# Three rearrangements in a macaron layer: one DMA queue, one set of transposes, one block of matmuls

**Profile.** The page is one execution under the profiler, slowest core; times in us unless marked ns, Lnnn a source line. Parts: engine busy times, 40 slices in busy tenths (PEclk is TensorE's granted clock), DMA queues, the critical chain, the costliest instruction groups (busy, mean ns, idle before and its releaser), DMA issues.

```text
span 8857.9 us, 50136 instructions; the slowest of 8 cores (8749.2 to 8857.9 us)
## 1 busy us (share of the span) xinstructions
PE 3531.8 (40%) x15884; PEld 1570.2 (18%) x15884; DVE 2658.4 (30%) x2722; ACT 1360.5 (15%) x1961; POOL 714.6 (8%) x596
## 2 busy tenths in 40 slices
PE   0000464234363555333362545343463535332464
PEld 0000221221121212221121212121121212121121
DVE  1222202573312112474303122364302132375302
ACT  2310110221010201121110201121110201021110
POOL 0000100001010101000010101000110101000110
PEclk9999888667787888667797878676797878766797
DMA  9897243302323243402233242401233232501243
GB/s 221 279 220 161 81 117 87 67 0 76 83 90 119 89 114 91 80 1 62 85 101 114 89 111 90 91 1 57 80 110 114 86 105 87 104 0 48 78 118 98
DMA packets 1008142, 842.26 MB, mean 95 GB/s; under 512 B 637968, under 2 KB 900112, under 8 KB 988176
## 3 DMA queue, kind: packets, MB, share of 16 engines
q1 hardware_dynamic: 969744, 620.94, 27.5%
q0 software_dynamic: 12800, 100.67, 3.9%
q10 hardware_dynamic: 25344, 117.45, 3.4%
HBM read 536.89 MB, written 167.77 MB: 80 GB/s over the span
## 4 chain that ended last, share of the span: by engine, by line
PE 33%; DVE 24%; DMA 21%; ACT 9%; SPq 6%; issue 5%; another core or an unknown queue 1%; DVEq 0%; ACTq 0%; POOL 0%; POOLq 0%
PE psA L533 11%; PE psA L540 10%; DMA dslab<-scr_dT 9%; PE psA L635 7%; SPq L60 5%; PE psA L781 4%; DVE s2v L574 3%; ACT gate_w L549 3%; DMA scr_hq<-hqb 3%; ACT u_w L552 3%; DVE hqi L602 2%; DVE hqb L605 2%; SPq L61 1%; DVE xkb L762 1%; DMA uslab<-scr_uT 1%
## 5 line engine op out<-in xcount | busy, mean ns | idle before, releaser
L635 PE MATMUL psA<-dslab,hqT 128*128 128x512 bf16 x4096 | 1092.3, 420 | 1943.2 <-DMA dslab<-scr_dT 1941.6
L533 PE MATMUL psA<-gslab,xqT 128*128 128x512 bf16 x4096 | 1009.5, 391 | 1531.2 <-DMA uslab<-scr_uT 882.7
L558 POOL TENSOR_TENSOR hbuf<-gate_w,u_w 128x512 f16<-128x512 f32 x512 | 648.0, 1266 | 6679.3 <-ACT u_w L552 6679.3
L540 PE MATMUL psA<-uslab,xqT 128*128 128x512 bf16 x4096 | 978.5, 382 | 0.0
L635 PEld LDWEIGHTS psA<-dslab,hqT 128*128 128x128 bf16 x4096 | 402.7, 105 | 2632.1 <-issue 2330.2
L533 PEld LDWEIGHTS psA<-gslab,xqT 128*128 128x128 bf16 x4096 | 380.4, 99 | 2133.5 <-issue 1762.3
L574 DVE TENSOR_REDUCE s2v<-hbuf 128x4 f32<-128x16384 f16 x16 | 275.5, 17217 | 1286.7 <-POOL hbuf L558 1286.7
L647 DVE SCALAR_TENSOR_TENSOR xres<-psA,dsc,xres 128x1024 f32<-128x1024 f32 x64 | 77.7, 1277 | 1913.9 <-PE psA L635 1913.9
L549 ACT ACTIVATE gate_w<-psA,gsc 128x512 f32<-128x512 f32 x512 | 352.9, 689 | 1764.0 <-PE psA L540 1763.8
L540 PEld LDWEIGHTS psA<-uslab,xqT 128*128 128x128 bf16 x4096 | 404.8, 99 | 498.3 <-issue 27.0
L781 PE MATMUL psA<-xkb,wkT 128*128 128x256 bf16 x1024 | 167.4, 342 | 766.2 <-DVE xkb L764 454.4
(11 more groups left out here) (216 smaller groups left out, 3240.0 us busy)
## 6 DMA issues: line engine op xcount, KB each, us to landing
gslab<-scr_gT SPq DMA_DIRECT2D x128, 1024.0 KB, 5.5
uslab<-scr_uT SPq DMA_DIRECT2D x128, 1024.0 KB, 8.0
dslab<-scr_dT SPq DMA_DIRECT2D x512, 256.0 KB, 3.0
scr_hq<-hqb ACTq DMA_DIRECT2D x64, 1024.0 KB, 3.9
wbat<-Wd POOLq DMA_DIRECT2D x8, 2048.0 KB, 65.1
xres<-x SPq DMA_DIRECT2D x4, 4096.0 KB, 13.5
mbat<-Wd SPq DMA_DIRECT2D x8, 2048.0 KB, 10.5
mbat<-Wg SPq DMA_DIRECT2D x8, 2048.0 KB, 22.2
```

The costliest lines, as they stand in the source:

```text
L533: inst = nc.tensor.matmul(psum(bk_g, IW), ap2(xqT[alt], ct * TTILE + sub * P, P), ap2(gslab[sb_], ct * IW, IW), start=(ct == 0), stop=(ct ...
L540: inst = nc.tensor.matmul(psum(bk_u, IW), ap2(xqT[alt], ct * TTILE + sub * P, P), ap2(uslab[sb_], ct * IW, IW), start=(ct == 0), stop=(ct ...
L558: G.inc(nc.gpsimd.tensor_mul(ap2(hbuf, sub * II + iw * IW, IW), gate_w[sb_][:], u_w[sb_][:]))
L635: inst = nc.tensor.matmul(psum(sub * NCW + cw, CW), ap2(hqT[hb], sub * P, P), ap2(dslab[hb], cw * CW, CW), start=(ic == 0), stop=(ic == NI ...
```

**Timings so far.**

| what | value |
|---|---|
| time, median of 2 runs | 8831.0 us (8816.62 to 8845.38) |
| the profiled execution: its time, its span | 8859.55 us, 8857.9 us (slowest core) |
| preamble (first layer norm starts) | 812.05 us into the span |
| attn of the first stage (last ffn eviction to next ffn's layer norm) | about 1575.5 to 2039.8 us |
| busy share: PE, DVE, ACT, POOL | 40%, 30%, 15%, 8% |
| mean granted TensorE clock | 0.803 on the slowest core |

**Task.**

```python
x = x + 0.5 * ffn(layernorm(x), w_gate, w_up, w_down)
x = x + attn(layernorm(x), w, u, mix_k, mix_v, mix_r, Wk, Wv, Wr, Wo)
x = x + 0.5 * ffn(layernorm(x), w_gate, w_up, w_down)

def attn(x, ...):                       # T = 4096, C = 1024 per core
    x_prev = shift_by_one_row(x)
    k  = (x_prev + mix_k * (x - x_prev)) @ Wk.T
    v  = (x_prev + mix_v * (x - x_prev)) @ Wv.T
    sr = sigmoid((x_prev + mix_r * (x - x_prev)) @ Wr.T)
    return (sr * wkv(w, u, k, v)) @ Wo.T   # wkv: a scan over T with running maximum

def ffn(x, w_gate, w_up, w_down):       # inner size 4096
    h = silu(bitlinear(x, w_gate)) * bitlinear(x, w_up)
    return bitlinear(h, w_down)
```

**Patch.**

1. In the preamble the second read of each weight (wbat) moves from GpSimd's queue to SyncE's; its guard moves with it.
2. In attn each of the 8 transposes of 1024 rows becomes two of 512 rows. Those of the first half are issued in the program's order right after the store of that half, and VectorE waits for the second half only before it mixes the first chunk that reads it (chunk 2).
3. The 24 matmul groups of the next chunk, with their evictions, are put in a list and emitted 8 at a time (PUMP_N is 8 here) after each visit to ScalarE in the first window, instead of all together after it. The first chunk's 24 groups are still emitted together.

```diff
-        qg = DmaQ(nc, ctx, "qg", nc.gpsimd, k=4)
+        qg = DmaQ(nc, ctx, "qg", nc.sync, k=4)
...
-                if bw:
-                    nc.gpsimd.wait_ge(V.sem, bw)
+                if wb_guard[b]:
+                    nc.sync.wait_ge(V.sem, wb_guard[b])
                 tok = qg.put(ap2(wbat[b], 0, BN),
                              win[nb * BW_ * P:(nb + 1) * BW_ * P, :])
...
-            for t_ in xn_toks:
-                qso.wait(nc.sync, t_)
+                qso.wait(nc.sync, tok)
+                htoks = []
+                for ct in range(NCT):
+                    htoks.append(qtr.put(
+                        ap2(xnT, ct * TQP + 16 + half * NSUB * P, ns * P),
+                        scr_xn[half * NSUB * P:(half * NSUB + ns) * P,
+                               ct * P:(ct + 1) * P],
+                        transpose=True))
+                xnT_toks_h.append(htoks)
...
-            for t_ in xnT_toks:
-                qtr.wait(V, t_)
+            wait_half(0)
...
+                wait_half(min(NHALF - 1, ((ch + 1) * ACH - 1) // (NSUB * P)))
...
+            def kvr_pump(n=-1):
+                while kvr_pend and n != 0:
+                    n -= 1
+                    ch, mi, dch = kvr_pend.pop(0)
...
+                    if mi == 0 and dch == 0:
+                        TE.wait(V, lerp_v[ch])
+                        S.wait(V, wkv_vdone.get(ch - 2, 0))
...
+            PUMP_N = (2 * NCT * 3 + 6 * NLW - 1) // (6 * NLW) * 2
...
                 if ch + 1 < NACH:
                     kvr_lerp(ch + 1)
+                    kvr_queue(ch + 1)
...
                     se1 = S.inc(nc.scalar.activation(b2w[:], b2w[:], ACT.Exp))
+                    kvr_pump(PUMP_N)
...
                     se2 = S.inc(nc.scalar.activation(bw_[:], bw_[:], ACT.Exp))
+                    kvr_pump(PUMP_N)
...
                     se3 = S.inc(nc.scalar.activation(rcw[:], rcw[:], ACT.Exp,
                                                      scale=-1.0))
+                    kvr_pump(PUMP_N)
...
-                    if not emitted_kvr:
-                        kvr_mms(ch + 1)
-                        emitted_kvr = True
                     while next_t < NTSUB and lws_needed[next_t] <= lw:
                         wo_mms(ch, next_t)
                         next_t += 1
+                kvr_pump()
```

More of the change, by code:

```diff
@@ L311, in build_nc @@
                 b = nb % 4
-                bw = wb_guard[b % len(wb_guard)] if False else wb_guard[b]
-                if bw:
-                    nc.gpsimd.wait_ge(V.sem, bw)
+                if wb_guard[b]:
+                    nc.sync.wait_ge(V.sem, wb_guard[b])
                 tok = qg.put(ap2(wbat[b], 0, BN),
@@ L710, in attn @@
             xn_toks = []
-            for half in range((NXF + NSUB - 1) // NSUB):
+            xnT_toks_h = []
+            NHALF = (NXF + NSUB - 1) // NSUB
+            for half in range(NHALF):
                 ns = min(NSUB, NXF - half * NSUB)
@@ L732, in attn, with wait_half @@
             sr_sl = [ab("sr_sb0", [P, NCT, ACH], F16), ab("sr_sb1", [P, NCT, ACH], F16)]
[L733 to L738, removed]
-            for t_ in xnT_toks:
-                qtr.wait(V, t_)
+            half_waited = set()
+            def wait_half(h):
+                if h not in half_waited:
+                    half_waited.add(h)
+                    for t_ in xnT_toks_h[h]:
+                        qtr.wait(V, t_)
+            wait_half(0)
             bdst = ap3(xnT, 15, NCT, TQP, 1)
@@ L766, in kvr_lerp @@
                 lerp_v[ch] = V.c
[L768 to L793, removed]
@@ new lines, in attn, with kvr_queue @@
+            kvr_pend = []
+            def kvr_queue(ch):
+                kvr_pend.extend((ch, mi, dch) for mi in range(3)
+                                for dch in range(NCT))
+            def kvr_pump(n=-1):
+                while kvr_pend and n != 0:
+                    n -= 1
+                    ch, mi, dch = kvr_pend.pop(0)
+                    slot = ch % 2
+                    wt, dst = ((wkT, k_sl[slot]), (wvT, v_sl[slot]),
+                               (wrT, sr_sl[slot]))[mi]
+                    if mi == 0 and dch == 0:
+                        TE.wait(V, lerp_v[ch])
+                        S.wait(V, wkv_vdone.get(ch - 2, 0))
+                    bank = 4 + (dch % 2)
+                    if bank in bank_free:
+                        e_, c_ = bank_free[bank]
+                        TE.wait(e_, c_)
+                    for ct in range(NCT):
+                        inst = nc.tensor.matmul(
+                            psum(bank, ACH),
+                            ap2(wt, ct * C + dch * P, P),
+                            ap2(xkb3, mi * NCT * ACH + ct * ACH, ACH),
+                            start=(ct == 0), stop=(ct == NCT - 1))
+                    TE.inc(inst)
+                    S.wait(TE)
+                    S.inc(nc.scalar.activation(
+                        ap2(dst, dch * ACH, ACH), psum(bank, ACH),
+                        ACT.Sigmoid if mi == 2 else ACT.Copy))
+                    bank_free[bank] = (S, S.c)
+                    if mi == 2 and dch == NCT - 1:
+                        kvr_te[ch] = TE.c
+                        sig_done[ch] = S.c
@@ L795, in attn @@
             kvr_lerp(0)
-            kvr_mms(0)
+            kvr_queue(0)
+            kvr_pump()
             NTSUB = ACH // P
@@ L841, in attn @@
                 V.wait(S, sig_done[ch])
-                emitted_kvr = not (ch + 1 < NACH)
                 next_t = 0
```

**Predicted.** It took attn to be bound by VectorE's chain of dependent steps and the preamble by the DMA engines. Sum: 8831 - 80 (evictions) - 20 (halves) + 15 (queue), about 8745 us, range 8650 to 8830.

**Effect.** Faster: a run takes 1.6% less time than it did.

| | before | after |
|---|---|---|
| time, median (lowest to highest) | 8842.87 us (8816.62 to 8884.96, 10 runs) | 8706.96 us (8671.56 to 8768.84, 11 runs) |
| ratio | | 0.984, 95% interval 0.981 to 0.987 |
| profiled execution: time, slowest span | 8859.55, 8857.9 us | 8687.87, 8686.3 us |

The change makes the kernel 1.6% faster (1.3 to 1.9%). The work itself is the same: in the pages, VectorE is busy 2658.6 us after and 2658.4 before, TensorE 3529.3 and 3531.8.

A forecast was written before the change was run, and what follows sets the result against it.

The forecast's parts named there:

- the main cause: attn's scan windows: VectorE waits 15.96 us for an exponential behind 24 evictions, 3.48 us where none stand between.
- the spread evictions: attn, 8 groups per visit: 4 to 10 us gained per chunk, twelve times, about 80 us.
- the halved transposes: attn's start: first half issued at 1623, after the weights' transposes, lands near 1636; 5 us gained four times, 20 us.
- the preamble with its moved reads: Preamble: Wd's four early reads now stand behind eight mean reads; 15 us lost, anything from 20 gained to 60 lost.
- The step that weighed the gaps: ScalarE, first window: 11.5 us idle hides first groups; second gap 2.75 us, logarithm 3 to 6 late; third some 10 free.
- The old loss: attn, between two windows: about 12.5 us lost in the first chunk, some 11 us in the second and third.
- the new wait: attn, chunks with spread evictions: 2 to 7 us of new waits per chunk.
- One reading under it: attn: eight k groups took 8 us with a slow start, so 5 to 9 us for the six remaining per visit.
- a DMA share of 92 to 99%: Preamble: DMA is busy 92 to 99%, so moving reads hardly changes the sum of work.
- The other side: Preamble: reads on SyncE delay transposes 10 us per batch, 16 batches, 160 us lost, near 8890; slower by over 2%: 0.04.

**Why the prediction was right, and which of its terms was wrong.**

The prediction was 8745 us, a gain of about 86 us; the medians moved by 136 us, ratio 0.984 (0.981 to 0.987), to 8706.96 us. The direction and the main cause were right, one term had the wrong sign. In the mean of the cores the spread evictions gained 94.9 us (forecast 80), the halved transposes 14.8 (forecast 20), and the preamble with its moved reads 24.2 where 15 lost were forecast. So about 39 of the 50 us that the forecast fell short are the queue's.

**The main cause is the order of ScalarE's queue.** Before, 24 evictions of the next chunk's k, v and sr stood between the two scan windows, and VectorE waited 15.96 us for the exponential behind them, where it waits 2.20 to 3.48 us otherwise. Emitted 8 at a time after ScalarE's three visits in the first window, they lie for the most part in time in which ScalarE had nothing to do. The three chunks concerned take 94.9 us less over the four attn blocks (1092.5 to 997.6 us, mean of the cores), of 138.7 us in all. With this part alone the kernel took 8712.62 us, against 8819.8 for the kernel before beside it, ratio 0.988 (0.982 to 0.994), and the chunks 997.8 us. With all 24 after the first visit, which starts the matmuls as early, the gain was gone (0.999, 0.996 to 1.002): the exponentials of the second visit came late instead, by a wait of 15.19 us. So it isn't an early start of TensorE that pays, but that each share of evictions fits, or nearly fits, the gap it is put in. The three parts do not hide one another: alone they gave 0.988, 0.995 and 0.999, which multiply to 0.982, and together 0.984.

**The size of that term.** The prediction said 2 to 7 us of new waits per chunk and 4 to 10 us gained, about 80 us for twelve chunks; it was 94.9 us, 7.9 per chunk. The step that weighed the gaps held in each of its three places: the first visit's gap hides its groups, the second is short and VectorE waits there, the third hides its groups apart from a table load. The old loss was sized rightly: it was taken as some 11.5 us per chunk over the 3.48 us that a wait with a table load takes, and the wait before the second window's product was 15.2 us in the mean of the twelve chunks and eight cores, 11.7 over that. What was put a little too high is the new wait. VectorE waits 3.9 us behind v's evictions where it waited 0.2, so 3.7 us are new, in the lower half of the 2 to 7, and about 8 remain where the sum took 6.7. One reading under it was off: 8 us were given to eight groups of k, and the row has six (48 matmuls in 8.30 us). It did no harm, as six groups took 7.07 us (k and v) and 5.40 us (sr) in the first chunk after the change, within the 5 to 9 us allowed.

**The queue: the sign was wrong.** The prediction put 15 us of loss on moving the second reads of the weights to SyncE, because the four early reads of Wd would then stand behind the mean reads. That loss is there: from the start of Wd's quantising to its transposes it is 126.6 us after and 109.7 before, 17 us more; the fourth of the reads landed at 206.7 us, after the quantising had begun (161.4), and at 110.5 before. What was left out is what those early reads had cost: SyncE's first parameter loads landed only when the copies queued by GpSimd were done (the fourth load 0.6 to 1.2 us after the last of them, in every core of eight profiles), and SyncE's issue of the first mean read came at 110.5 us before and at 83.7 after. The transposes that follow Wd's quantising took 221.7 us instead of 235.5 up to those of Wg; four other profiles that leave the preamble alone have 228.0 there in the mean, so about half of that step is a matter of the run.

The preamble ends 24.2 us sooner in the two profiles compared. Five profiles with the old queue have it at 761 to 778 us, the two with the new one at 740.3 and 753.6, so the means differ by 21 us. With the queue moved alone the kernel took 8778.58 us against 8819.8, ratio 0.995 (0.992 to 0.999). That it was the early reads and not the kind of queue that held SyncE up is shown by leaving them on GpSimd and only holding the first back: the first mean read was then issued at 82.4 us. Whether moving them to SyncE is worth more than holding them back is not settled: held back, the reads compete with the mean reads, and the quantising starts at 181.5 us instead of 158.6 to 161.4, but takes no longer than before (108.6 us), and the one such profile ends its preamble at 756.7 us, against 753.6 and 740.3 with the reads on SyncE.

**What the DMA share hid.** The prediction argued from a DMA share of 92 to 99% that moving reads hardly changes the work. The share stayed so (0.93 after in the first 600 us). It told that the engines were occupied, not that the transfer on the path was among those being served. In "DMA: Bandwidth & Descriptors", under "Queues, rings and completion order", the Trainium skill says that each DMA engine takes turns between the queues that have work, a packet at a time. The trace agrees as far as it goes: one 4 KB load from SyncE's queue took 108.2 us to land with GpSimd's early reads about, and 80.9 us without them, with the four weight copies on GpSimd's queue in both. The packets fit as well: in the first 112 us before, SyncE's queue moved 5200 packets with 0.02 MB and GpSimd's 896 with 16.78 MB, so with turns of a packet each the small ones outlast the large.

**The halves.** The prediction said 20 us, five per block, as SyncE issues the weights' transposes until late and the first half can't go earlier. The stretch from attn's layer norm to the first mixing is 14.8 us shorter in all than in the profile before. That it comes so near to 20 is in part luck: five profiles with whole transposes have the first mixing 66.3 to 68.6 us after the layer norm, 67.4 in the mean; after, it is at 64.9, which makes 10 us in four blocks. The 5 us were read in one block of one core. The pause between the weights' transposes and the rows', which is what the halves can close up, is 2.4 us in the mean of the cores and blocks of that profile, and 2.4 to 5.0 in the five. By themselves the halves moved the time by nothing that these runs resolve (8789.58 us against 8803.9, ratio 0.999, 0.995 to 1.002), with the first mixing at 61.2 us. The cause is shown: with the transposes of two of the four weights moved behind the first half's, the first half went when its store had landed, the mixing started at 53.6 us, and the kernel took 8741.84 us against 8803.9, ratio 0.993 (0.990 to 0.996). The halves are worth what the line in front of them allows.

**The other side.** The prediction's way to a slower kernel was that the reads on SyncE would delay the transposes by 10 us per batch. The step that would show it, from Wd's transposes to Wg's, did not grow (235.5 us before, 221.7 after), nor did the next, from Wg's to Wu's (163.8 and 162.0).

**What stays open.** Why the step from Wd's transposes to Wg's is somewhat shorter with the reads on SyncE (218.6 and 221.7 us, against 225.1 to 235.5 in five profiles with the old queue) was not tried. Nor was a later or other place for the four copies of the projection weights, after which SyncE's loads still land (near 84 us).

**What to carry to other kernels.**

An eviction or any helper work that an engine does for a later stage delays whatever stands behind it on that engine's queue; read the idle time before each of the engine's instructions, and put in each gap no more than fits, since a whole batch put early only moves the wait (15.96 us before, 15.19 us with all of it early). An early start of a transfer pays only if what stands ahead of it on the issuing engine is gone: look at what that engine issues before it. In a stretch where the DMA engines are full, prefetches that nobody needs yet can hold up the small loads on the path (here by 27 us), and the share of DMA time doesn't show it.

**What the runs showed of the hardware that was not expected.**

- The issue of a small load can hold the issuing engine. The fourth load of 1024 single values took SyncE 85.44 us to issue before and 75.24 after, while GpSimd's copies ran; nothing behind it was issued in that time. Such a load landed 0.6 to 1.2 us after GpSimd's last queued copy, in every core of eight profiles.
- TensorE started slowly after a wait. The windows of the kernel after, over the six groups of k behind the first visit in the first chunk and then over the six of v behind the second (stretch, length, busy time of PE, PEld, DVE, ACT and POOL with counts, granted clock, DMA share, GB/s):

```profile
1671.00:1674.60 3.60, 3.60 (x18) 2.59 (x19) 3.50 (x10) 0.49 (x2) 0.00 (x0) 0.52 0.00 0
1674.60:1677.90 3.30, 3.30 (x33) 2.95 (x31) 3.30 (x10) 1.53 (x4) 0.00 (x0) 1.00 0.02 5
1684.40:1688.00 3.60, 3.51 (x18) 2.58 (x19) 3.39 (x4) 0.60 (x2) 0.00 (x0) 0.54 0.00 0
1688.40:1692.00 3.60, 3.60 (x35) 3.22 (x34) 2.02 (x2) 1.50 (x5) 0.00 (x0) 1.00 0.00 0
```

TensorE had been idle for 7.75 us before the groups of k. The granted clock was 0.52 at first, so nearly all at 1.2 GHz, and 1.00, 2.4 GHz, afterwards: 18 matmuls are recorded in 3.60 us, then 33 in 3.30. Splitting the block of matmuls into shares with idle time between them repeated this cost: in this chunk the groups of v, after 4.69 us of idle, pay it again, with 0.54 at first (six groups in 7.07 us, against 5.40 for those of sr, after 2.67 us). The difference, 1.7 us, is by estimate nearly half of the 3.71 us that VectorE waits behind the evictions of v.

- A change of ScalarE's table cost its consumer 1.28 us. VectorE waits 3.48 us for the first exponentials with a load in between and 2.20 us without. In "ScalarE: Activation LUTs", under "What ACT_TABLE_LOAD costs", the Trainium skill states 1.28 us for the load and 1.38 us more for a drain. The load agrees (1.28 us in the records); the drain doesn't appear in this wait, and the measurement decides.
- Eight transposes of a weight took SyncE between 10.3 and 18.5 us to issue, in different blocks, cores and profiles, by the same code. Eight of the rows took 10.54 us whole and 10.55 us halved, so half the rows did not halve the issue.
